# Two gated networks end by halves of their tiles, and a channel scale is folded into weights in an earlier stage

## The chip, the cores and the metric

The kernel runs on the 8 cores of one Trainium2 chip, each on its own two of the 16 sequences; no core talks to another. The time is the device's, in microseconds (us), of the slowest core. TensorE multiplies and transposes, VectorE, ScalarE and GpSimd work on rows and columns, SyncE issues the DMAs. Each engine runs its instructions in order, and they wait for one another by semaphores.

## The reference

Four layers in a row, each with a residual and a layer norm behind it (post-norm), on x of 16 sequences x 256 tokens x 256 channels, in f32:

```python
x = norm(x + softmax_attention(x, Wqkv, Wproj))           # 16 heads of 16, causal
g = (x @ gate_w.T) * gate_s                               # ternary weights, 704 inner channels
u = (x @ up_w.T) * up_s
x = norm(x + (silu(g) * u @ down_w.T) * down_s)           # f0: down_s is one scale per output channel
x = norm(x + linear_attention(x, ...))                    # gated delta rule, 16 key heads, 32 value heads
x = norm(x + (gelu(x @ G.T) * (x @ U.T)) @ D.T)           # f1: 4-bit weights with a scale per 32, 2048 inner channels
norm(x) = (x - mean(x)) / sqrt(var(x) + 1e-5)             # over the 256 channels
```

## The kernel before

A core holds its 512 tokens as four tiles of 128 rows (X, 128x4x256), two for each sequence, and beside them the transposed rows in columns: XT in f32, and XT split into a rounded high part XH and the rest, the low part XL. A product in f32 precision is three matmuls, high by high, high by low, low by high.

Four functions follow each other, and all engines meet between them (a barrier): softmax_attention, gated_ffn as f0, linear_attention, gated_ffn as f1. In each, every engine has its own list of instructions.

**softmax_attention.** The order is written out by hand in steps (L144): 16 units (two sequences, eight pairs of heads each) are scored and weighed, and every engine walks through the same steps with its own functions. In weigh(j), TensorE makes the crossed scores, ScalarE the exponentials, GpSimd masks them (L207), and TensorE sums two units at a time (sums, L300), one step behind. When j is 13, the first sequence's out_project follows: TensorE projects (L339), VectorE adds the residual (L462) and takes the norm's statistics, and GpSimd makes the reciprocal root rstd (L61) between its masks of units 13 and 14. When j is 16, turn_rows turns the first sequence's normed rows. The second sequence's out_turn, out_project, turn_rows and low_rows stand at the end of the stage.

**Norm** (L27) has one set of buffers. vector_stats (L46), vector_var (L53, L56), GpSimd's root (L61), vector_rows (L68, one instruction for a tile), TensorE's transposes (L76, two for a tile), ScalarE's copies from PSUM (L85: XT and XH, one for each half of the channels), VectorE's low part XL (L93, the same). In the softmax stage it works on two tiles at a time, in the gated networks on four.

**gated_ffn.** The inner channels go in pieces of 128 (f0: 6, the last of 64; f1: 16). For each, TensorE makes gate and up (L618) and, two pieces later, adds the down product (L591) of all four tiles in PSUM banks 4 to 7; the last piece tells VectorE after two tiles and after four (down_half). f0's down weights wd lie in SBUF as loaded, and rest_of_weights and split take them apart into high and low (L546, L640). Behind the last piece:

```python
for half in range(2):
    dve.wait_ge(s["down_half"], half + 1)
    ...
    v.tensor_tensor(scaled[:, tiles, :], src, down_scale..., ALU.mult)   # L707, f0 only
    v.tensor_tensor(rows, src, rows, ALU.add)                            # L710; f1: one instruction, L712
dve.wait_ge(s["res"], 2)
```

Then comes the norm over all four tiles. f0 turns and copies its rows for the linear attention; f1 stores them by two DMAs (L579), for tiles 0 and 1 and for 2 and 3. f1 also begins with a norm (before), that of the linear attention's output, over four tiles.

Of the kernel before, what the change touches and what calls it, by code (L numbers as in the profile page):

```python
# [26 lines left out]
class Norm:  # L27


    def __init__(self, ctx, nc, name, tiles):  # L30
        def sb(what, shape):
            return ctx.enter_context(nc.sbuf_tensor(f"{name}_{what}", shape, F32))

        self.tiles = tiles
        self.stats = sb("stats", [P, tiles, 6])
        self.mv = sb("mean_var", [P, tiles, 2])
        self.var = sb("var_eps", [P, tiles])
        self.rstd = sb("rstd", [P, tiles])

        names = "var_steps rstd_done xn_done xn_turned high_kept low_kept".split()  # L40
        self.s_step, self.s_rstd, self.s_xn, self.s_turned, self.s_high, self.s_low = (ctx.enter_context(nc.semaphore(f"{name}_{n}")) for n in names)

    def vector_stats(self, nc, dve, X, u):

        for k in range(self.tiles):
            last = nc.vector.bn_stats(self.stats[:, k, :], X[:, u * self.tiles + k, :])  # L46
        last.then_inc(self.s_step, 1)

    def vector_var(self, nc, dve, u):

        dve.wait_ge(self.s_step, u * 3 + 1)
        for k in range(self.tiles):
            last = nc.vector.bn_aggr(self.mv[:, k, :], self.stats[:, k, :])  # L53
        last.then_inc(self.s_step, 1)
        dve.wait_ge(self.s_step, u * 3 + 2)
        nc.vector.tensor_scalar(self.var[:, :], self.mv[:, :, 1], LN_EPS, None, ALU.add).then_inc(self.s_step, 1)  # L56

    def gpsimd_rstd(self, nc, pool, mhalf, u):

        pool.wait_ge(self.s_step, u * 3 + 3)  # L60
        nc.gpsimd.tensor_tensor(self.rstd[:, :], self.var[:, :], mhalf[:, 0:self.tiles], ALU.pow).then_inc(self.s_rstd, 1)  # L61

    def vector_rows(self, nc, dve, X, u):

        dve.wait_ge(self.s_rstd, u + 1)
        for k in range(self.tiles):
            row = X[:, u * self.tiles + k, :]
            nc.vector.tensor_scalar(row, row, self.mv[:, k, 0:1], self.rstd[:, k:k + 1], ALU.subtract, ALU.mult).then_inc(self.s_xn, 1)  # L68

    def tensor(self, nc, pe, X, banks, ident, u, odd_even):  # L70

        for k in range(self.tiles):
            pe.wait_ge(self.s_xn, u * self.tiles + k + 1)
            for kk in range(2):
                cols = slice(kk, 256, 2) if odd_even else slice(kk * P, kk * P + P)
                last = nc.tensor.transpose(banks[kk][:, k * P:k * P + P], X[:, u * self.tiles + k, cols], ident[:, :])  # L76
# [20 lines left out]
def softmax_attention(nc, c, X, XT, XH, XL, xT, w_qkv, w_proj, NB, constants, later, s_later, packed, values):  # L97
# [11 lines left out]
    with ExitStack() as ctx:  # L109
# [18 lines left out]
        norm = Norm(ctx, nc, "sa_norm", 2)  # L128
# [46 lines left out]

        def before(what, i):
# [23 lines left out]
        def _(pool):  # L200
# [10 lines left out]
            def out_project(b):  # L211
                norm.gpsimd_rstd(nc, pool, c["mhalf"], b)

# [10 lines left out]
        def _(pe):  # L224
# [117 lines left out]
            def turn_rows(b):  # L342
                pe.wait_ge(*before("turn_rows", b))
                norm.tensor(nc, pe, X, [bank[:, k, :] for k in banks("turn_rows", b)], c["ident"], b, False)
# [11 lines left out]
        def _(act):  # L356
# [51 lines left out]
            def turn_rows(b):  # L408
                norm.scalar(nc, act, [bank[:, k, :] for k in banks("turn_rows", b)], None, XH, b)
# [9 lines left out]
        def _(dve):  # L419
# [50 lines left out]
            def low_rows(b):  # L470
                norm.vector_low(nc, dve, [bank[:, k, :] for k in banks("turn_rows", b)], XH, XL, b)
# [20 lines left out]
def gated_ffn(nc, name, c, X, XT, XH, XL, wgu, wd, scaled_by, sizes, func, gate_scale, up_scale, down_scale, odd_even, out, s_stored, ahead=None):  # L492
# [11 lines left out]
    with ExitStack() as ctx:  # L504
# [9 lines left out]
        norm = Norm(ctx, nc, name + "_norm", 4)  # L514
        names = "w_scaled w_high w_low gated upped gate_kept inter h_high h_low down down_half scaled res passed ahead_high".split()
# [4 lines left out]
        before_banks = [bank[:, 4, :], bank[:, 5, :]]  # L520
        if down_scale is not None:
            scaled = sb("down_scaled", [P, 4, 256])

# [25 lines left out]
        def _(pool):  # L549
# [22 lines left out]
            norm.gpsimd_rstd(nc, pool, c["mhalf"], 0)  # L572
# [10 lines left out]
        def _(pe):  # L583
# [14 lines left out]
            if before is not None:  # L598
                before.tensor(nc, pe, X, before_banks, c["ident"], 0, odd_even)

                pe.wait_ge(before.s_high, 2)
# [23 lines left out]
            if out is None:  # L625
                norm.tensor(nc, pe, X, tail_banks, c["ident"], 0, odd_even)

        @block.scalar
        def _(act):
# [21 lines left out]
            if before is not None:  # L651
                before.scalar(nc, act, before_banks, None, XH, 0)
# [13 lines left out]
            if out is None:  # L666
                norm.scalar(nc, act, tail_banks, XT, XH, 0)

        @block.vector
        def _(dve):  # L670
# [31 lines left out]
            for half in range(2):  # L702
                dve.wait_ge(s["down_half"], half + 1)
                tiles = slice(2 * half, 2 * half + 2)
                src, rows = bank[:, 4 + 2 * half:6 + 2 * half, 0:256], X[:, tiles, :]
                if down_scale is not None:
# [1240 lines left out]
```

## Time and profile before

| | us |
|---|---|
| median of 3 runs (777.93 to 785.49) | 778.14 |
| the profiled execution, its own time | 777.99 |
| its span, on core 6, the slowest | 776.3 |
| spans of the other cores | 770.7 to 774.4 |

| stage on core 6 | from, us |
|---|---|
| softmax_attention | 0 |
| gated_ffn f0: first activation | 77.0 |
| linear_attention: first matmul | 116.4 |
| gated_ffn f1: first statistics | 690.6 |

The page gives the busy time of each engine over the span; here the timelines of short stretches matter more. In a timeline each line is an instruction, or a run of equal ones (x2, from the first start to the last end); in brackets stands how long the engine had been idle and what released it. PEclk is TensorE's granted clock, 1.00 for 2.4 GHz and 0.50 for 1.2 GHz.

### The profile page before, as it was taken

To read this page: it belongs to the slowest core of one execution; us is meant where nothing else is said; L and a number is where in the kernel's file an instruction comes from. 1 tells how busy PE (TensorE), PEld (TensorE's weight loads), DVE (VectorE), ACT (ScalarE), POOL (GpSimd) and SP (SyncE) were. 2 spreads that over 40 slices of the span, in tenths; PEclk is the share of its full clock that TensorE was granted. 3 is DMA by queue.
4 is the path that set the end of the run, shared out by engine and by line. 5 is a ranking of instruction groups with operands and counts; after the bars stand their busy time and mean duration, and the time that the engine had idled before them with its cause. 6 is when DMAs were issued, how large, how long until landed. Compare 5 with 4: busy or idle time off the path is not lost. (4 is left out here: it accounts for less than half of the span.)

```text
span 776.3 us, 16038 instructions; the slowest of 8 cores (770.7 to 776.3 us)
## 1 busy us (share of the span) xinstructions
PE 690.5 (89%) x6185; PEld 594.7 (77%) x6185; DVE 586.6 (76%) x1094; ACT 437.9 (56%) x991; POOL 372.2 (48%) x364
## 2 busy tenths in 40 slices
PE   5995958779899999999999999999999987649995
PEld 4763747568788888888888888888888877648885
DVE  1684356789898898988989889898998963455554
ACT  1352534357767676765767766666676656324441
POOL 2341615335446565564645646457465453335440
PEclk9998986779999999999999999999999999958998
DMA  8700001422304314043140431405222000740000
GB/s 249 235 2 2 1 0 32 68 28 44 83 10 73 45 40 82 14 71 41 44 84 12 73 51 33 84 1 84 22 63 55 16 15 14 115 63 0 2 1 28
DMA packets 22987, 38.36 MB, mean 49 GB/s; under 512 B 4800, under 2 KB 11008, under 8 KB 22144
## 3 DMA queue, kind: packets, MB, share of 16 engines
q1 hardware_dynamic: 22912, 37.34, 24.4%
q8 instruction: 50, 0.82, 0.5%
q14 instruction: 25, 0.20, 0.1%
HBM read 36.74 MB, written 0.59 MB: 48 GB/s over the span
## 5 line engine op out<-in xcount | busy, mean ns | idle before, releaser
L1347 DVE SCALAR_TENSOR_TENSOR conv_out<-delta_banks,taps_head,conv_out 128x510 f32<-128x510 f32 (+2 forms) x192 | 139.5, 739 | 6.7 <-ACT conv_out L1164 4.7
L1430 DVE TENSOR_TENSOR y<-delta_banks,c_level 128x512 f16<-128x512 f32 x112 | 77.3, 690 | 27.5 <-PE delta_banks L1660 25.4
L1079 POOL TENSOR_TENSOR y_cols_low<-XT,y_cols_high 128x1024 fp32r<-128x1024 f32 x14 | 33.2, 2370 | 80.1 <-ACT y_cols_high L1188 80.1
L1374 DVE TENSOR_TENSOR delta_matrices<-delta_banks,decay 128x768 f32<-128x768 f32 x64 | 58.2, 952 | 16.5 <-PE delta_banks L1609 15.2
L1253 ACT ACTIVATE x<-delta_banks 128x512 f16<-128x512 f32 x80 | 47.6, 595 | 28.8 <-PE delta_banks L1678 28.7
L1567 PE MATMUL delta_banks<-XT_high,w_kqv_high 128*128 128x512 f32 x128 | 56.9, 445 | 5.8 <-PEq L504 3.1
L1164 ACT ACTIVATE conv_out<-delta_banks,taps_head 128x512 f32<-128x512 f32 x64 | 43.8, 685 | 29.4 <-PE delta_banks L1567 29.3
L1677 PEld LDWEIGHTS delta_banks<-y,t 128*128 128x128 f16 x640 | 44.7, 103 | 16.3 <-issue 9.5
L1359 DVE TENSOR_TENSOR_SCAN decay<-decays_spread,decay_seeds 128x256 f32<-128x256 f32 x60 | 56.1, 936 | 0.0
L1677 PE MATMUL delta_banks<-y,t 128*128 128x64 f16 x640 | 51.9, 198 | 3.5 <-DVE y L1430 3.1
L1258 ACT ACTIVATE t<-delta_banks 128x512 f16<-128x512 f32 x80 | 48.1, 602 | 11.1 <-PE delta_banks L1678 11.1
L1567 PE MATMUL delta_banks<-XT_high,w_kqv_low 128*128 128x512 f32 x128 | 52.3, 409 | 0.0
L1567 PE MATMUL delta_banks<-XT_low,w_kqv_high 128*128 128x512 f32 x128 | 52.3, 408 | 0.0
L1678 PE MATMUL delta_banks<-t,y 128*128 128x64 f16 x640 | 51.2, 197 | 0.0
L1192 ACT ACTIVATE conv_out<-conv_out 128x512 f32<-128x512 f32 x64 | 41.2, 644 | 16.4 <-DVE conv_out L1347 16.4
L1063 POOL TENSOR_TENSOR qk_squares<-conv_out 128x512 f32<-128x512 f32 x32 | 33.3, 1040 | 30.5 <-ACT conv_out L1192 30.5
L1107 POOL TENSOR_SCALAR_AFFINE_SELECT m<-delta_matrices 128x512 f16<-128x512 f32 x32 | 19.6, 637 | 57.3 <-DVE delta_matrices L1374 57.3
L1697 PE MATMUL delta_banks<-w_solved,delta_matrices 128*128 128x128 f32 x256 | 36.5, 285 | 9.9 <-DVE w_solved L1452 9.9
L1083 POOL TENSOR_TENSOR o_gain_pow<-o_gain_in,c_mhalf 128x8 f32<-128x8 f32 x16 | 26.2, 1637 | 37.9 <-DVE o_gain_in L1384 37.9
L1678 PEld LDWEIGHTS delta_banks<-t,y 128*128 128x128 f16 x640 | 43.7, 101 | 0.2
L1071 POOL TENSOR_TENSOR qk_rnorm<-qk_norm,c_mhalf 128x4 f32<-128x4 f32 x32 | 33.6, 1050 | 20.1 <-ACT qk_norm L1196 20.1
L1630 PE MATMUL delta_banks<-w_out_high,y_cols_high 128*128 128x256 f32 x128 | 38.3, 299 | 4.5 <-DVE y_cols_low L1411 3.3
(225 smaller groups left out, 2236.4 us busy)
## 6 DMA issues: line engine op xcount, KB each, us to landing
w_kqv_head<-in_w_in SPq DMA_DIRECT2D x16, 512.0 KB, 11.3
decays_spread<-decay_scratch SPq DMA_DIRECT2D x15, 512.0 KB, 10.1
w_z_head<-in_w_in SPq DMA_DIRECT2D x16, 256.0 KB, 5.9
w_out_head<-in_w_out SPq DMA_DIRECT2D x16, 256.0 KB, 10.4
up_words<-in_pg SPq DMA_DIRECT2D x1, 1024.0 KB, 9.5
up_words<-in_pu SPq DMA_DIRECT2D x1, 1024.0 KB, 12.0
up_words<-in_pd SPq DMA_DIRECT2D x1, 1024.0 KB, 15.1
delta_matrices<-in_sg SPq DMA_DIRECT2D x8, 128.0 KB, 6.0
```

Of the source, the lines that this page charges most:

```text
L1164: a.activation(cv[:, ct, :], bank[:, PB[ct], :], ACT.Copy, scale=cw[:, m % 2, ct, 3:4]).then_inc(s["conv_scaled"], 1)
L1192: a.activation(cv[:, ct, :], cv[:, ct, :], ACT.Silu).then_inc(s["silu_done"], 1)
L1253: a.activation(halves(flat(X16), lv, 0), packed(bank[:, XB[0], :], lv), ACT.Copy).then_inc(s["x_kept"], 1)
L1258: a.activation(halves(flat(T16), lv, 1), packed(bank[:, XB[1], :], lv), ACT.Copy).then_inc(s["t_kept"], 1)
L1347: v.scalar_tensor_tensor(acc[:, :, lag:256], raw[:, :, 0:256 - lag], cw[:, m % 2, ct, 3 - lag:4 - lag], acc[:, :, lag:256], ALU.mult, ALU. ...
L1359: v.tensor_tensor_scan(D[:, k, 0:256], by[:, k, :], seed[:, k, 0:256], 0.0, ALU.mult, ALU.add)
L1374: v.tensor_tensor(MP2[:, m % 3, 2 * b:2 * b + 2, part, :], bank[:, keys_bank(m, b, part), 0:384].unsqueeze(1).to_broadcast([P, 2, 384]), D ...
L1430: v.tensor_tensor(Y16[:, lv, :, :].rearrange("p g (b two s) -> p g b two s", two=2, s=1 << lv)[:, :, :, 0, :], bank[:, YB, :].rearrange("p ...
L1567: ins = t.matmul(bank[:, PB[ct], :], a[:, kk, ct * P:ct * P + P], b[:, kk, :], start=kk == 0 and k == 0, stop=kk == 1 and k == 2)
L1630: last = t.matmul(bank[:, 6 + b, tt * 256:tt * 256 + 256], rows[:, j, o:o + P], w_rows[:, j, :], start=n == 0, stop=n == 5)
L1677: t.matmul(packed(bank[:, XB[0], o:o + 64], lv), T16[:, g, blocks[k]], halves(Y, lv, 0), start=True, stop=True)
L1678: last = t.matmul(packed(bank[:, XB[1], o:o + 64], lv), Y, halves(T16[:, g, blocks[k]], lv, 1), start=True, stop=True)
```

## The change

1. Norm gets groups: buffers for each group of tiles. Its transposes write into a pair of PSUM banks, and ScalarE's copy and VectorE's low part are one instruction over both banks in place of two.
2. In f0 and f1 the norm at the end goes by two groups of two tiles: residual, statistics and variance of the first half, then of the second, then the rows of both; GpSimd makes two roots of two columns in place of one of four. f0's transposes, copies and low parts go by halves as well.
3. f0's multiply by the channels' scale (L707) and its buffer are gone, so the residual is one instruction for a half. The scale is multiplied into the down weights wd in SBUF, by GpSimd in the softmax stage, behind the root of the first sequence.

```diff
 class Norm:
+    def tile(self, u, k):
+        return k * self.groups + u if self.strided else u * self.tiles + k
+
+    def part(self, columns, u):
+        if self.strided:
+            return columns.rearrange("p a (k g c) -> p (a k) g c", g=self.groups, c=P)[:, :, u, :]
+        n = self.tiles * P
+        return columns[:, :, u * n:u * n + n]
...
-    def scalar(self, nc, act, banks, XT, XH, u):
+    def scalar(self, nc, act, pair, XH, u, XT=None):
 
         act.wait_ge(self.s_turned, u + 1)
-        n = self.tiles * P
-        for kk in range(2):
-            for out in ((XH,) if XT is None else (XT, XH)):
-                last = nc.scalar.activation(out[:, kk, u * n:u * n + n], banks[kk][:, 0:n], ACT.Copy)
-            last.then_inc(self.s_high, 1)
-
-    def vector_low(self, nc, dve, banks, XH, XL, u):
-
-        n = self.tiles * P
-        for kk in range(2):
-            dve.wait_ge(self.s_high, u * 2 + kk + 1)
-            last = nc.vector.tensor_tensor(XL[:, kk, u * n:u * n + n], banks[kk][:, 0:n], XH[:, kk, u * n:u * n + n], ALU.subtract)
-        last.then_inc(self.s_low, 1)
+        if XT is not None:
+            nc.scalar.activation(self.part(XT, u), self.turned(pair), ACT.Copy)
+        nc.scalar.activation(self.part(XH, u), self.turned(pair), ACT.Copy).then_inc(self.s_high, 1)
+
+    def vector_low(self, nc, dve, pair, XH, XL, u):
+
+        dve.wait_ge(self.s_high, u + 1)
+        nc.vector.tensor_tensor(self.part(XL, u), self.turned(pair), self.part(XH, u), ALU.subtract).then_inc(self.s_low, 1)
...
 # softmax_attention, GpSimd
             def out_project(b):
                 norm.gpsimd_rstd(nc, pool, c["mhalf"], b)
+                if b == 0:
+                    pool.wait_ge(s_later, 16 * len(later))
+                    for weights, by in to_scale:
+                        g.tensor_tensor(weights, weights, by, ALU.mult)
...
 # gated_ffn
-        norm = Norm(ctx, nc, name + "_norm", 4)
+        norm = Norm(ctx, nc, name + "_norm", 2, groups=2)
...
-        tail_banks = [bank[:, 0, :], bank[:, 1, :]]
+        tail_banks = [bank[:, 2 * u:2 * u + 2, 0:256] for u in range(2)]
...
 # gated_ffn, VectorE
             for half in range(2):
                 dve.wait_ge(s["down_half"], half + 1)
-                tiles = slice(2 * half, 2 * half + 2)
-                src, rows = bank[:, 4 + 2 * half:6 + 2 * half, 0:256], X[:, tiles, :]
-                if down_scale is not None:
-                    v.tensor_tensor(scaled[:, tiles, :], src, down_scale[:, :].unsqueeze(1).to_broadcast([P, 2, 256]), ALU.mult).then_inc(s["scaled"], 1)
-                    dve.wait_ge(s["scaled"], half + 1)
-                    src = scaled[:, tiles, :]
-                    v.tensor_tensor(rows, src, rows, ALU.add).then_inc(s["res"], 1)
-                else:
-                    v.scalar_tensor_tensor(rows, src, whole_scale, rows, ALU.mult, ALU.add).then_inc(s["res"], 1)
-            dve.wait_ge(s["res"], 2)
-            norm.vector_stats(nc, dve, X, 0)
-            norm.vector_var(nc, dve, 0)
-            norm.vector_rows(nc, dve, X, 0)
+                src, rows = bank[:, 4 + 2 * half:6 + 2 * half, 0:256], X[:, 2 * half:2 * half + 2, :]
+                v.scalar_tensor_tensor(rows, src, whole_scale, rows, ALU.mult, ALU.add).then_inc(s["res"], 1)
+                dve.wait_ge(s["res"], half + 1)
+                norm.vector_stats(nc, dve, X, half)
+                norm.vector_var(nc, dve, half)
+            for half in range(2):
+                norm.vector_rows(nc, dve, X, half)
             if out is None:
-                norm.vector_low(nc, dve, tail_banks, XH, XL, 0)
+                for half in range(2):
+                    norm.vector_low(nc, dve, tail_banks[half], XH, XL, half)
...
 # program, the last arguments of softmax_attention
-                              (a["pg"], a["pu"], a["pd"]), values)
+                              (a["pg"], a["pu"], a["pd"]), values,
+                              [(wd[:, 0:5, :], ds[:, :].unsqueeze(1).to_broadcast([P, 5, 256])), (wd[0:64, 5, :], ds[0:64, :])])
```

GpSimd's roots, TensorE's transposes and ScalarE's copies at the end of the networks run in the same way over both halves (for u in range(2)). The strided form of Norm is used nowhere in this version.

## Rows read from the trace of the kernel before

**Rows 1.** The page of core 6: its span and the spread of the cores.

```profile
span 776.3 us, 16038 instructions; the slowest of 8 cores (770.7 to 776.3 us)
```

**Rows 2.** Timeline, core 6, softmax stage: start, duration (us), instruction, idle before.

```profile
59.05 0.69 DVE L462 TENSOR_TENSOR X<-sa_banks,X 128x512 f32<-128x512 f32 x1 [1.97 <-PE sa_banks L339]
...
61.79 1.27 POOL L207 TENSOR_SCALAR_AFFINE_SELECT sa_exps<-sa_exps 128x512 f32<-128x512 f32 x2
...
61.86 1.35 DVE L68 TENSOR_SCALAR X<-X,sa_norm_mean_var,sa_norm_rstd 128x256 f32<-128x256 f32 x2 [0.40 <-POOL sa_norm_rstd L61]
...
62.71 0.99 PE L76 MATMUL sa_banks<-c_ident,X 128*128 128x128 f32 x4 [0.33 <-DVE X L68]
...
63.63 0.86 PE L300 MATMUL sa_banks<-sa_exps,sa_v_rows 128*32 128x256 f32 x16
```

**Rows 3.** Second projection, core 6, core 0; core 6 by windows (0.50 is PEclk).

```profile
67.40 3.40 PE L339 MATMUL sa_banks<-sa_w_proj,sa_out_cols 128*128 128x256 f32 x8 [0.69 <-ACT sa_out_cols L406]
...
66.97 1.99 PE L339 MATMUL sa_banks<-sa_w_proj,sa_out_cols 128*128 128x256 f32 x8 [0.69 <-ACT sa_out_cols L406]
...
68.00:69.00 1.00, 1.00 (x4) 0.79 (x3) 0.00 (x0) 0.00 (x0) 0.00 (x0) 0.50 0.00 0
```

**Rows 4.** Timeline of core 6, softmax stage: the second sequence's norm and copies.

```profile
70.83 0.69 DVE L462 TENSOR_TENSOR X<-sa_banks,X 128x512 f32<-128x512 f32 x1 [4.84 <-PE sa_banks L339]
...
72.63 0.17 DVE L56 TENSOR_SCALAR sa_norm_var_eps<-sa_norm_mean_var 128x2 f32<-128x2 f32 x1
...
72.89 0.70 POOL L61 TENSOR_TENSOR sa_norm_rstd<-sa_norm_var_eps,c_mhalf 128x2 f32<-128x2 f32 x1 [9.83 <-DVE sa_norm_var_eps L56]
...
73.62 0.73 DVE L68 TENSOR_SCALAR X<-X,sa_norm_mean_var,sa_norm_rstd 128x256 f32<-128x256 f32 x2 [0.82 <-POOL sa_norm_rstd L61]
...
74.95 0.66 ACT L85 ACTIVATE XT_high<-sa_banks 128x256 fp32r<-128x256 f32 x2 [7.61 <-PE sa_banks L76]
...
75.37 0.76 DVE L93 TENSOR_TENSOR XT_low<-sa_banks,XT_high 128x256 fp32r<-128x256 f32 x2 [1.01 <-ACT XT_high L85]
```

**Rows 5.** Timeline of core 6: end of f0 and start of the linear attention.

```profile
104.92 0.69 DVE L707 TENSOR_TENSOR f_down_scaled<-f_banks,f_ds 128x512 f32<-128x512 f32 x1 [1.55 <-PE f_banks L591]
...
110.85 1.38 DVE L68 TENSOR_SCALAR X<-X,f_norm_mean_var,f_norm_rstd 128x256 f32<-128x256 f32 x4 [1.12 <-POOL f_norm_rstd L61]
...
111.31 1.97 PE L76 MATMUL f_banks<-c_ident,X 128*128 128x128 f32 x8 [5.72 <-DVE X L68]
...
113.32 0.60 ACT L85 ACTIVATE XT<-f_banks 128x512 f32<-128x512 f32 x1 [9.37 <-PE f_banks L76]
...
115.42 0.69 DVE L93 TENSOR_TENSOR XT_low<-f_banks,XT_high 128x512 fp32r<-128x512 f32 x1 [0.29 <-ACT XT_high L85]
...
116.43 0.76 PE L1567 MATMUL delta_banks<-XT_high,w_kqv_high 128*128 128x512 f32 x1 [3.15 <-PEq L504]
```

**Rows 6.** GpSimd's groups by line and shape, whole span: busy us, mean ns, idle before.

```profile
L1048 POOL TENSOR_TENSOR w_kqv_low<-w_kqv_head,w_kqv_high 128x1024 fp32r<-128x1024 f32 x15 | 35.6, 2373 | 0.0
...
L1091 POOL TENSOR_TENSOR y_rows<-y_rows,o_gain 128x512 f32<-128x512 f32 x31 | 31.6, 1039 | 3.2 <-DVE o_gain L1388 3.2
...
L565 POOL TENSOR_TENSOR f_down_weights<-f_values,delta_matrices 128x256 f32<-128x256 fp8e4 x16 | 10.4, 647 | 0.0
...
L546 POOL TENSOR_TENSOR f_down_low<-f_wd,f_down_high 64x256 fp32r<-64x256 f32 x1 | 1.2, 1183 | 0.0
```

**Rows 7.** Timeline of core 6: start of f1.

```profile
697.26 1.08 ACT L85 ACTIVATE XT_high<-f_banks 128x512 fp32r<-128x512 f32 x2 [0.83 <-PE f_banks L76]
...
700.27 1.05 PE L618 MATMUL f_banks<-XT_low,f_gate_up_high 128*128 128x512 f32 x2
```

**Rows 8.** Timeline of core 6: end of f1.

```profile
767.58 1.41 DVE L712 SCALAR_TENSOR_TENSOR X<-f_banks,X 128x512 f32<-128x512 f32 x2 [1.42 <-PE f_banks L591]
...
772.17 1.38 DVE L68 TENSOR_SCALAR X<-X,f_norm_mean_var,f_norm_rstd 128x256 f32<-128x256 f32 x4 [1.12 <-POOL f_norm_rstd L61]
```

**Rows 9.** Core 6, window in the linear attention: busy by engine, PEclk 0.57, DMA, GB/s.

```profile
125.00:126.00 1.00, 0.30 (x1) 0.00 (x0) 0.87 (x1) 0.66 (x2) 0.06 (x1) 0.57 0.00 0
```

More of the change, by code:

```diff
@@ L66, in vector_rows, with tensor @@
         for k in range(self.tiles):
-            row = X[:, u * self.tiles + k, :]
-            nc.vector.tensor_scalar(row, row, self.mv[:, k, 0:1], self.rstd[:, k:k + 1], ALU.subtract, ALU.mult).then_inc(self.s_xn, 1)
-    def tensor(self, nc, pe, X, banks, ident, u, odd_even):
+            row = X[:, self.tile(u, k), :]
+            nc.vector.tensor_scalar(row, row, self.mv[:, u, k, 0:1], self.rstd[:, u, k:k + 1], ALU.subtract, ALU.mult).then_inc(self.s_xn, 1)
+    def tensor(self, nc, pe, X, pair, ident, u, odd_even):
+        step = self.groups * P if self.strided else P
         for k in range(self.tiles):
@@ L75, in tensor, with turned, softmax_attention @@
                 cols = slice(kk, 256, 2) if odd_even else slice(kk * P, kk * P + P)
[L76 removed]
+                last = nc.tensor.transpose(pair[:, kk, k * step:k * step + P], X[:, self.tile(u, k), cols], ident[:, :])
         last.then_inc(self.s_turned, 1)
[L79 removed]
+    def scalar(self, nc, act, pair, XH, u, XT=None):
         act.wait_ge(self.s_turned, u + 1)
[L82 to L97 removed]
+        if XT is not None:
[4 more added lines that the diff above has]
+        nc.vector.tensor_tensor(self.part(XL, u), self.turned(pair), self.part(XH, u), ALU.subtract).then_inc(self.s_low, 1)
+    def turned(self, pair):
+        return self.part(pair, 0) if self.strided else pair
+def softmax_attention(nc, c, X, XT, XH, XL, xT, w_qkv, w_proj, NB, constants, later, s_later, packed, values, to_scale):
     H = 16
@@ L127, in softmax_attention @@
         aoT = sb("out_cols", [P, 2, 256])
-        norm = Norm(ctx, nc, "sa_norm", 2)
+        norm = Norm(ctx, nc, "sa_norm", 2, groups=2)
         unpack = Unpack(ctx, nc, packed, values)
@@ L174, in banks, with rows_turned @@
             return k, k + 1
+        def rows_turned(b):
+            k = banks("turn_rows", b)[0]
+            return bank[:, k:k + 2, 0:256]
         def before(what, i):
@@ L343, in turn_rows @@
                 pe.wait_ge(*before("turn_rows", b))
-                norm.tensor(nc, pe, X, [bank[:, k, :] for k in banks("turn_rows", b)], c["ident"], b, False)
+                norm.tensor(nc, pe, X, rows_turned(b), c["ident"], b, False)
             def low_rows(b):
@@ L408, in turn_rows @@
             def turn_rows(b):
-                norm.scalar(nc, act, [bank[:, k, :] for k in banks("turn_rows", b)], None, XH, b)
+                norm.scalar(nc, act, rows_turned(b), XH, b)
             def nothing(i):
@@ L470, in low_rows @@
             def low_rows(b):
-                norm.vector_low(nc, dve, [bank[:, k, :] for k in banks("turn_rows", b)], XH, XL, b)
+                norm.vector_low(nc, dve, rows_turned(b), XH, XL, b)
             def nothing(i):
@@ L489, in _, with gated_ffn @@
             steps(score, turn, weigh, nothing, out_project, turn_rows, low_rows)
-def gated_ffn(nc, name, c, X, XT, XH, XL, wgu, wd, scaled_by, sizes, func, gate_scale, up_scale, down_scale, odd_even, out, s_stored, ahead=None):
+def gated_ffn(nc, name, c, X, XT, XH, XL, wgu, wd, scaled_by, sizes, func, gate_scale, up_scale, odd_even, out, s_stored, ahead=None):
     IT = len(sizes)
@@ L571, in _ @@
                 g.tensor_tensor(low_w, whole_w, high_w, ALU.subtract)
-            norm.gpsimd_rstd(nc, pool, c["mhalf"], 0)
+            for u in range(2):
+                norm.gpsimd_rstd(nc, pool, c["mhalf"], u)
         @block.sync
@@ L625, in _ @@
             if out is None:
-                norm.tensor(nc, pe, X, tail_banks, c["ident"], 0, odd_even)
+                for u in range(2):
+                    norm.tensor(nc, pe, X, tail_banks[u], c["ident"], u, odd_even)
         @block.scalar
@@ L666, in _ @@
             if out is None:
-                norm.scalar(nc, act, tail_banks, XT, XH, 0)
+                for u in range(2):
+                    norm.scalar(nc, act, tail_banks[u], XH, u, XT)
         @block.vector
```

34 lines of the change are left out of this document (16 added, 18 removed).

## The prediction

> **What bounds the kernel now.** I read the page first: the profiled execution has a span of 776.3 us [rows 1], its own time is 777.99 us, so 1.7 us lie around the span; the median of the three runs is 778.14 us, 0.15 us above it. I make the sum against 777.99. Most of the span is the linear attention between about 116 and 690 us, which the change leaves alone. It touches four short stretches in which one thing waits for the next: the end of the softmax stage, the end of the first gated network (f0), and the start and end of the second (f1). So I took the timeline of each engine there, and read it as a chain. All numbers are of core 6, the slowest, unless another is named.
>
> In the softmax stage the work of the second sequence ends last. TensorE's weighted sums of the last pair of units start at 63.63 us [rows 2]; behind them come, one after the other, the copy on ScalarE, a transpose, the division on VectorE, four transposes, a copy, the projection at 67.40 [rows 3], the residual at 70.83 and the norm [rows 4]. Nothing else is running, so a delay of those sums moves the end of the stage by as much. What the sums wait for are two masks on GpSimd (61.79 for 1.27, so to 63.06), and TensorE itself, which turns the first sequence's normed rows from 62.71 [rows 2]. The masks thus have about 0.55 us of slack. The end of f0 is a chain too: residual from 104.92, rows normed from 110.85, transposes from 111.31, four copies from 113.32, the last low part ending at 116.11, the next stage's first matmul at 116.43 [rows 5].
>
> **The channels' scale, moved.** Two VectorE multiplies leave f0's end, and two GpSimd multiplies (128x1280 and 64x256) go into the softmax stage, behind the first reciprocal root and ahead of the last two masks. The wait for the loads in front of them is free: VectorE passes the same wait ahead of its first residual at 59.05, and there the last event was TensorE's projection [rows 2]. No DMA is moved. Queued behind the multiplies on GpSimd are those two masks, and the sums wait for both.
>
> The trace has no such multiply. From below: a 128x512 f32 multiply takes 1.04 us and a 128x256 one 0.65 [rows 6], so 0.39 for each 256 columns more: 1.04 + 3 x 0.39 = 2.21 for 1280 columns, and 0.65 for the second, 2.9 in all. From above: the 128x1024 subtraction takes 2.37 [rows 6], 2.97 by columns for 1280, and the 64x256 one 1.18 [rows 6], 4.15 in all. Zero is excluded, since the masks stand behind them in the same queue. I take 3.1, the plain rate of the f32 multiply (1.04/512 x 1536), the same kind of operation. The masks then end at 63.06 + 3.1 = 66.16, and the sums start 2.5 us later, after the slack of 0.55; by the bounds 2.3 to 3.6.
>
> The GPSIMD Engine Reference of the Trainium skill (section 3.1) gives 4497 ns for a two-input operation over 2048 columns, against the row's 1.04 us for 512; an estimate from that page is 1536/2048 x 4.50 = 3.4 us for the two, and the sum below would end 0.3 us later by it.
>
> VectorE's normed rows of the first sequence (61.86) take 1.35 us beside the masks, and the same two of the second sequence 0.73 with GpSimd idle [rows 2, 4]. They will be held up by the long multiply too, perhaps to 65; TensorE's transposes then end by about 65.7, still ahead of the masks, so I cost this at nothing. If GpSimd is the one held up, each multiply grows, and that is in the upper bound.
>
> TensorE is idler before the sums. Its clock fell to 0.50 (1.2 GHz) in the second from 68 us after sparse work; core 6's projection took 3.40 us, core 0's, at the high level, 1.99 [rows 3]. Core 6 has paid the projection already. With the work later the fall may catch the sums and the four transposes before it as well: 0 to 1.4 us (the difference of the two projections); I take 0.4.
>
> **One copy in place of two.** At the end of the softmax stage two 128x256 copies (0.66 together from 74.95) become one 128x512, 0.60 in f0 [rows 4, 5]. The low part started at 75.37, beside the second copy, and ended at 76.13 [rows 4]. It now starts at 75.58 and takes 0.69 [rows 5], to 76.27: 0.14 lost. At the start of f1 two 128x512 copies, 1.08 us together, become one of 1024 columns; the low part now starts after the whole of it but is first read at 700.27, behind four matmuls [rows 7], so I cost this at nothing. Without that cover it would be some 0.2.
>
> **The end of f0 by halves.** The second sequence's norm in the softmax stage is the pattern of one half: residual add at 70.83, last step of the variance ending 72.80 (72.63 + 0.17), root on GpSimd 72.89 to 73.59, two rows from 73.62 for 0.73 [rows 4]. That is 1.97 us from residual to variance. The first half's residual starts at 104.92 as before [rows 5]; its variance ends at 106.89, the second half's, behind it on VectorE, at 108.86. The second down half is there by then: in f1 the two residual adds ran back to back, 1.41 us for both [rows 8]. The second root, of two columns, ends 0.09 + 0.70 later, 109.65; the first half's rows are normed under it. The second half's rows run 109.68 to 110.41, against 112.23 before (110.85 + 1.38) [rows 5].
>
> TensorE begins 0.46 us after the first row and needs 1.97 for eight transposes [rows 5], so 0.99 for four: 109.32 to 110.31, and for the second half 110.14 to about 111.15. The four copies (first at 113.32, low part of the last at 115.42, hence 2.07 for four) start at 110.35 and end at 112.42, ScalarE in turn being the limit; the last low part ends at 112.42 + 0.03 + 0.69 = 113.14 against 116.11 [rows 5]. Gain 3.0. If the first rows are held up by the root (as beside the masks, by up to 0.7) it is 2.3; if the transposes run at the high clock it is at most 3.3, since the copies follow one another.
>
> **The end of f1.** The same pattern from 767.58: variances to 771.52, root to 772.31, last rows 772.34 to 773.07, against 773.55 (772.17 + 1.38) [rows 8]. The second store goes 0.5 us earlier; the first goes earlier still, so they collide less. Bounds 0.3 to 0.6. SyncE waits for nothing new.
>
> **Sum:** + 2.5 (masks) + 0.4 (clock) + 0.15 (copies) - 3.0 (f0) - 0.5 (f1) = - 0.45. From 777.99 this is 777.5 us, no change that can be measured. With all terms at their good ends: 2.3 + 0.15 - 3.3 - 0.6 = - 1.45, 776.5; at their bad ends: 3.6 + 1.4 + 0.15 - 2.3 - 0.3 = + 2.55, 780.5.
>
> **Rivals.**
> *The multiply wins over the ends (slower).* Place: GpSimd's queue ahead of the last two masks. It decides as soon as the masks come more than about 3.5 us later than now (3.0 + 0.5 less the copies' 0.15, plus the slack of 0.55, with the clock left out), so from a price of 3.9 us for the two multiplies. For it: the 64x256 at 1.18 us and rates that rise while VectorE works [rows 6]; against it: the f32 multiplies at 1.04. At 4.15 and a clock loss of 1.4 it gives 780.5.
> *The ends win (faster).* TensorE's clock was still low for most of the second from 125 us (0.57 on the mean, 0.50 being 1.2 GHz and 1.00 being 2.4) [rows 9], some 9 us behind the next stage's first matmul at 116.43. If the shorter idle time keeps the clock up or lets it return some 4 us earlier, half of that comes back where TensorE is the limit: about 2 us, so 775.5. Against it: TensorE still idles for 3 us and more ahead of the transposes and for 2 us behind them.
> *The halves do nothing.* VectorE does the variance of half one before the second residual add, so the second half starts only at 106.89, 1.97 us behind the first. If the roots were the limit, f0 would gain only the removed multiply, 2 x 0.69 less overlap, about 0.7 us [rows 5]; that gives 779.8. Against it: the root of two columns took 0.70 and hides behind the rows.
>
> **Chances.** Forecast (776.5 to 779) 0.55; multiply wins (to 781) 0.22; ends win (775 to 776.5) 0.13; halves do nothing 0.05; none of these 0.05. The range 775.2 to 780.8 takes in all but the far ends. Even these lie within 7.8 us, the 1% that a measurement of this kernel can tell from no change: faster 0.02, same 0.95, slower 0.03.
>
> **What would show it.** Right: two multiplies on GpSimd of 2.2 to 2.6 and 0.5 to 0.7 us at about 61.8, masks ending near 66.2, sums some 2.5 us later than 63.63; from f0's residual to the next stage's first matmul 8.5 us in place of 11.5 (116.43 - 104.92); last rows in f1 5.5 us after the first residual in place of 6.0. Wrong: masks that still end near 63, or after 67; a last copy in f0 that waits for transposes; a stage between 116 and 690 us that is longer or shorter by more than 2 us for the clock's sake.

## The result, and the profile after

The changed kernel takes 786.16 us (median of 20 runs, 782.74 to 845.88) against 779.13 for the kernel before (20 runs). The ratio is 1.0077 with a 95% interval of 1.0057 to 1.0098: some 6 us slower (0.77% of 779.13). That is less than the 1% that the prediction named as the least that can be told from no change, but the interval leaves out 1, and the time lies outside the range of the prediction. Ratios and spans compare only executions in which neither half of the chip ran at a lower clock than the other, and of e5's profiled execution, in which one half did, only cores 4 to 7 are read.

The profiled execution of the changed kernel took 782.74 us. Its page, span and TensorE's clock in 40 slices:

```profile
span 781.0 us, 16036 instructions; the slowest of 8 cores (775.2 to 781.0 us)
...
PEclk9996796779999999999999999999999999968998
```

The same slices of the kernel before:

```profile
PEclk9998986779999999999999999999999999958998
```

The fourth slice (59 to 78 us) fell from 8 to 6 and the fifth from 9 to 7: end of the softmax stage and start of f0. In [rows 1] the slowest core was core 6 at 776.3 us; now it is core 1. The spans of the cores with their mean granted clock, after (the slowest, and the fastest):

```profile
core 1: 781.0 us, clock 0.925
...
core 5: 775.2 us, clock 0.942
```

**What the change does in the softmax stage.** GpSimd's timeline, core 1 (start, us, instruction, idle before and its releaser):

```profile
60.16 0.72 POOL L74 TENSOR_TENSOR sa_norm_rstd<-sa_norm_var_eps,c_mhalf 128x2 f32<-128x2 f32 x1 [3.52 <-DVE sa_norm_var_eps L69]
60.85 3.60 POOL L232 TENSOR_TENSOR f_wd<-f_wd,f_ds 128x1280 f32<-128x1280 f32 x2
64.41 1.27 POOL L223 TENSOR_SCALAR_AFFINE_SELECT sa_exps<-sa_exps 128x512 f32<-128x512 f32 x2
```

GpSimd's groups by shape split the 3.60 us (busy us, mean ns, idle before):

```profile
L232 POOL TENSOR_TENSOR f_wd<-f_wd,f_ds 128x1280 f32<-128x1280 f32 x1 | 2.9, 2877 | 0.0
L232 POOL TENSOR_TENSOR f_wd<-f_wd,f_ds 64x256 f32<-64x256 f32 x1 | 0.8, 768 | 0.0
```

The masks, which followed the root directly in [rows 2], stand behind both multiplies. VectorE's two rows, 1.35 us together in [rows 2], now take 3.69, until the multiplies end. TensorE's last sums and the second projection start at 65.73 and 70.86, and everything from the transposes at 64.02 on runs at the low clock. VectorE, then TensorE, core 1:

```profile
60.91 3.69 DVE L81 TENSOR_SCALAR X<-X,sa_norm_mean_var,sa_norm_rstd 128x256 f32<-128x256 f32 x2 [0.40 <-POOL sa_norm_rstd L74]
...
64.02 1.33 PE L90 MATMUL sa_banks<-c_ident,X 128*128 128x128 f32 x4 [2.58 <-DVE X L81]
...
65.73 1.51 PE L320 MATMUL sa_banks<-sa_exps,sa_v_rows 128*32 128x256 f32 x16 [0.39 <-POOL sa_exps L223]
...
67.74 0.69 PE L331 MATMUL sa_banks<-c_ident,sa_out_sums 128*128 128x128 f32 x2 [0.50 <-ACT sa_out_sums L420]
...
70.86 3.78 PE L359 MATMUL sa_banks<-sa_w_proj,sa_out_cols 128*128 128x256 f32 x8 [0.69 <-ACT sa_out_cols L426]
```

The sums take 1.51 us (0.86 in [rows 2]) and the projection 3.78 (1.99 on core 0 and 3.40 on core 6 in [rows 3]). The clock by windows of 1 us on core 1 (busy us of PE, PEld, DVE, ACT, POOL, then PEclk, DMA share, GB/s):

```profile
62.00:63.00 1.00, 0.00 (x0) 0.00 (x0) 1.00 (x1) 0.00 (x0) 1.00 (x1) 0.97 0.00 0
63.00:64.00 1.00, 0.00 (x0) 0.01 (x1) 1.00 (x2) 0.00 (x0) 1.00 (x2) 0.50 0.00 0
...
86.00:87.00 1.00, 1.00 (x4) 0.77 (x3) 0.00 (x0) 1.00 (x3) 0.27 (x1) 0.59 0.00 0
87.00:88.00 1.00, 1.00 (x6) 0.82 (x5) 0.22 (x1) 0.17 (x1) 0.75 (x1) 1.00 0.00 0
```

TensorE had been idle since 61.44 (2.58 us ahead of the transposes at 64.02; 0.33 in [rows 2]). The clock fell at 62.94 (a mean of 0.97 over that microsecond is 0.06 us at 0.50) and came back only at 86.8, 24 us later, when f0's matmuls had been running for 4.5 us. On six of the eight cores it stayed low without a break from about 63 to 87 us; on cores 5 and 7 from 64 or 65 to 74 or 75 and from 78 or 79 to 88 or 89. Before, cores 0, 2, 4 and 5 ran this tail at the high clock until 72 to 73 us (the other four lost it between 66 and 69), as core 0 does in this row of the kernel before:

```profile
66.00:68.00 2.00, 1.31 (x8) 0.97 (x7) 0.00 (x0) 0.60 (x1) 0.00 (x0) 1.00 0.00 0
```

**What it does at the ends of the networks.** End of f0, core 1 (the answers to [rows 5]); the first residual, then TensorE, then VectorE:

```profile
109.72 0.69 DVE L725 SCALAR_TENSOR_TENSOR X<-f_banks,X 128x512 f32<-128x512 f32 x1 [1.55 <-PE f_banks L609]
...
113.92 2.12 PE L90 MATMUL f_banks<-c_ident,X 128*128 128x128 f32 x8 [3.53 <-DVE X L81]
...
118.56 0.77 PE L1582 MATMUL delta_banks<-XT_high,w_kqv_high 128*128 128x512 f32 x1 [2.52 <-PEq L524]
...
114.46 0.73 DVE L81 TENSOR_SCALAR X<-X,f_norm_mean_var,f_norm_rstd 128x256 f32<-128x256 f32 x2 [0.27 <-POOL f_norm_rstd L74]
...
117.20 0.69 DVE L103 TENSOR_TENSOR XT_low<-f_banks,XT_high 128x512 fp32r<-128x512 f32 x1 [0.42 <-ACT XT_high L98]
```

The first residual starts at 109.72. From there to the end of the last low part it is 117.89 - 109.72 = 8.17 us, against 116.11 - 104.92 = 11.19 in [rows 5]: 3.0 us gained. From the last low part to the next stage's first matmul it is 0.67 us, against 0.32: 0.35 given back. (Both are the same on all eight cores, within 0.01 us.)

End of f1, core 1 (the answers to [rows 8]):

```profile
773.05 0.69 DVE L725 SCALAR_TENSOR_TENSOR X<-f_banks,X 128x512 f32<-128x512 f32 x1 [1.41 <-PE f_banks L609]
...
777.79 0.74 DVE L81 TENSOR_SCALAR X<-X,f_norm_mean_var,f_norm_rstd 128x256 f32<-128x256 f32 x2 [0.26 <-POOL f_norm_rstd L74]
```

From the first residual to the last rows it is 5.48 us against 5.97: 0.5 gained.

**Where the time went, on all cores.** From the timelines of all eight cores of the two profiled executions:

| stage, mean of eight cores | before | after | change |
|---|---|---|---|
| masks of the last two units start | 61.1 | 64.7 | +3.5 |
| last sums start | 63.0 | 66.0 | +3.0 |
| last sums to f0's first matmul | 13.8 | 16.5 | +2.7 |
| f0's last down product to the next stage's first matmul | 10.83 | 8.16 | -2.7 |
| linear attention, first matmul to f1's first statistics | 572.2 | 573.7 | +1.5 |
| f1's first residual to last rows | 5.97 | 5.48 | -0.5 |
| span | 773.7 | 777.5 | +3.9 |

Up to the start of f0, 5.7 us are lost; the ends gain 3.2; the rest is the linear attention, whose instructions the change leaves alone. But the time is that of the slowest core. Taken over the timed executions, single cores differ as follows. The experiments below stand beside them, and the number of executions is in brackets. The median and the share of late cores are taken over all cores of these executions; ± is the 95% interval of the mean. The ratio is against the executions of the kernel before that ran beside each set. These have medians of 778.9 us (beside after), 779.0 (e1 to e4) and 779.2 (e5 to e7), so the rows can be compared; the row "before" is of those beside e1 to e4.

| kernel (executions) | median core, us | slowest core, mean, us | slowest less the eight's median, us | cores over 5 us above the median core | ratio of the time, 95% interval |
|---|---|---|---|---|---|
| before (25) | 774.3 | 777.7 | 3.6 ± 0.8 | 2% | |
| after (16) | 777.6 | 784.2 | 6.6 ± 1.1 | 14% | 1.0077 (1.0057 to 1.0098) |
| e1_scale_behind_masks (11) | 770.7 | 776.6 | 5.9 ± 1.7 | 15% | 0.9983 (0.9958 to 1.0007) |
| e2_scale_only (12) | 777.9 | 782.1 | 4.2 ± 1.1 | 2% | 1.0056 (1.0032 to 1.0079) |
| e3_tensor_kept_busy (10) | 776.2 | 779.6 | 3.4 ± 1.7 | 6% | 1.0018 (0.9989 to 1.0047) |
| e4_late_scale_and_filler (5) | 767.2 | 771.2 | 4.3 ± 1.0 | 7% | 0.9908 (0.9877 to 0.9939) |
| e5_filler_in_softmax_too (3) | 766.5 | 769.2 | 3.0 ± 3.1 | 0% | 0.9900 (0.9864 to 0.9935) |
| e6_scale_only_behind_masks (12) | 773.0 | 776.6 | 3.9 ± 1.5 | 3% | 0.9998 (0.9976 to 1.0019) |
| e7_halves_and_a_delay (11) | 772.3 | 777.2 | 4.9 ± 2.1 | 3% | 1.0000 (0.9974 to 1.0026) |

So of the 6.5 us by which the slowest core is later (784.2 - 777.7), 3.5 are what the middle of an execution's eight cores loses on the mean (3.3 by the medians in the table), and 3.0 come because the slowest of the eight now stands 6.6 us above their median instead of 3.6.

### The profile page after: what moved, and what is told of

Read it like the earlier page. It is cut to its first block and busy times, and to the rows that moved or that the text cites. A ratio compares the mean times of both kernels' runs of the same rounds, so it can differ in the third digit from the quotient of the medians.

```text
span 781.0 us, 16036 instructions; the slowest of 8 cores (775.2 to 781.0 us)
## 1 busy us (share of the span) xinstructions
PE 697.3 (89%) x6185; PEld 599.2 (77%) x6185; DVE 589.5 (75%) x1091; ACT 437.8 (56%) x988; POOL 377.3 (48%) x368
## 5 line engine op out<-in xcount | busy, mean ns | idle before, releaser
L1389 DVE TENSOR_TENSOR delta_matrices<-delta_banks,decay 128x768 f32<-128x768 f32 x64 | 58.2, 953 | 16.5 <-PE delta_banks L1624 15.2
L1207 ACT ACTIVATE conv_out<-conv_out 128x512 f32<-128x512 f32 x64 | 41.2, 644 | 16.5 <-DVE conv_out L1362 16.5
```

What stands on the lines that cost most here:

```text
L1207: a.activation(cv[:, ct, :], cv[:, ct, :], ACT.Silu).then_inc(s["silu_done"], 1)
L1389: v.tensor_tensor(MP2[:, m % 3, 2 * b:2 * b + 2, part, :], bank[:, keys_bank(m, b, part), 0:384].unsqueeze(1).to_broadcast([P, 2, 384]), D ...
```

## The experiments

**e1: the multiplies moved behind the last masks,** everything else as changed:

```diff
             def out_project(b):
-                norm.gpsimd_rstd(nc, pool, c["mhalf"], b)
-                if b == 0:
+                if b == 1:
                     pool.wait_ge(s_later, 16 * len(later))
                     for weights, by in to_scale:
                         g.tensor_tensor(weights, weights, by, ALU.mult)
+                norm.gpsimd_rstd(nc, pool, c["mhalf"], b)
```

> The changed kernel, with the two multiplies of GpSimd moved from ahead of the last two masks to behind them (ahead of the second sequence's root, where GpSimd idles for some 10 us). Theory 1 (the multiplies ahead of the masks, and the fall of TensorE's clock that they bring, are the whole loss): the last sums start at about 63 us and the first gated network's first matmul comes at 75 to 79 us as before, not at 82 to 83; the two ends keep their gains of 2.7 and 0.5 us; so about 3 us faster than before, ratio 0.995 to 0.998. Rival (the new ends of the networks shift the linear attention to a worse clock): the softmax stage ends early, but the linear attention stays at 574 to 578 us on most cores and the time is no better than before, ratio 1.000 to 1.005.

GpSimd's timeline, core 4:

```profile
61.46 1.27 POOL L223 TENSOR_SCALAR_AFFINE_SELECT sa_exps<-sa_exps 128x512 f32<-128x512 f32 x2
62.70 3.62 POOL L231 TENSOR_TENSOR f_wd<-f_wd,f_ds 128x1280 f32<-128x1280 f32 x2
...
72.81 0.70 POOL L74 TENSOR_TENSOR sa_norm_rstd<-sa_norm_var_eps,c_mhalf 128x2 f32<-128x2 f32 x1 [6.49 <-DVE sa_norm_var_eps L69]
```

The multiplies cost as much as ahead of the masks (3.62 us against 3.60), but 6.49 us of idle GpSimd still follow them. The sums start at 63.30 there and take 0.86 us. f0 starts at 75.2 to 78.4 us on the cores (81.7 to 83.4 with the multiplies ahead), both ends keep their gains (8.16 and 5.47 us), and the median core is at 770.7: 6.9 us better than after, 3.6 better than before. So the place of the multiplies, and not their work, costs the 5.7 us up to f0. Yet the time is that of before (0.9983), because the slowest core did not follow. In the profiled execution seven cores lie at 769.3 to 771.5 us and one at 776.3 (the slowest, and another core of the same die):

```profile
core 0: 776.3 us, clock 0.933
core 1: 770.0 us, clock 0.942
```

Core 0 took 578.3 us in the linear attention, the others 571.1 to 574.0, and by its mean clock it spent 2 x (1 - 0.933) x 776.3 = 104 us at 1.2 GHz, where the others spent 86 to 93. On core 0 the windows show the low clock from 628 to 642 us too, where the others are low for half as long or not at all.

**e2: the move alone.** The kernel before, with the multiplies in the softmax stage ahead of the masks, and f0's multiply (L707) gone:

```diff
             def out_project(b):
                 norm.gpsimd_rstd(nc, pool, c["mhalf"], b)
+                if b == 0:
+                    pool.wait_ge(s_later, 16 * len(later))
+                    for weights, by in to_scale:
+                        g.tensor_tensor(weights, weights, by, ALU.mult)
...
-            gated_ffn(nc, "f0", c, X, XT, XH, XL, wgu, wd, None, [P] * 5 + [64], ACT.Silu, gs, us, ds, False, None, None,
+            gated_ffn(nc, "f0", c, X, XT, XH, XL, wgu, wd, None, [P] * 5 + [64], ACT.Silu, gs, us, None, False, None, None,
```

> The kernel before with one part of the change alone: the two multiplies ahead of the last two masks, and VectorE's multiply at the end of the first gated network gone. Norms and ends as before. Theory 1: the last sums start near 66 us, the first gated network's first matmul at 82 to 83 us, the end of that network 1.3 us shorter; in all 4 to 7 us slower than before, ratio 1.005 to 1.009. Rival: the multiplies cost less than the multiply that they replace plus 1 us, ratio 0.998 to 1.002.

f0 starts at 81.7 to 82.6 us, as late as after, and the ratio is 1.0056. f0's last down product to the next matmul takes 9.49 us: 1.34 less than before (10.83). The full change has 8.16. So of the 2.67 us that the end of f0 gains, half comes from the multiply that is gone (two of 0.69 us in [rows 5]) and half from the halves with their merged copies. The spread of the cores stays as before (4.2 us, 2%), although this profile, too, has cores with much low clock:

```profile
core 0: 781.3 us, clock 0.925
...
core 6: 774.3 us, clock 0.937
```

**e3: TensorE kept busy while the masks are late.** The changed kernel, with 14 transposes ahead of the first sequence's and 2 ahead of the last sums:

```diff
             def sums(g):
+                if g == 7:
+                    fill(2)
...
             def turn_rows(b):
+                if b == 0:
+                    pe.wait_ge(*before("out_turn", 1))
+                    fill(14)
```

> The changed kernel with 16 more transposes of the identity on TensorE, which nothing reads, in its wait for the late rows and masks (14 ahead of the first sequence's transposes, 2 ahead of the last sums). The masks stay as late. Theory 1, its second half (about 2.3 us of the loss in the softmax stage are the clock's fall, 2.5 us the masks): the last sums still start near 66 us, but run in 0.9 us in place of 1.5, and from them to the first gated network's first matmul it takes 13 to 15 us in place of 16.6; 2 us faster than the changed kernel, ratio to before 1.003 to 1.006. Rival (the clock falls anyway, and only the masks count): as the changed kernel, 16.6 us and 1.006 to 1.010.

The masks are as late as after (sums at 65.5 to 66.5). On cores 2 and 5 the clock stayed up and the tail was short; on the others it fell at 65 to 67 us all the same. The sums and the second projection, core 2:

```profile
65.45 0.86 PE L326 MATMUL sa_banks<-sa_exps,sa_v_rows 128*32 128x256 f32 x16 [0.42 <-POOL sa_exps L223]
...
69.22 1.99 PE L365 MATMUL sa_banks<-sa_w_proj,sa_out_cols 128*128 128x256 f32 x8 [0.69 <-ACT sa_out_cols L435]
```

and core 3:

```profile
66.55 1.34 PE L326 MATMUL sa_banks<-sa_exps,sa_v_rows 128*32 128x256 f32 x16
...
71.48 3.78 PE L365 MATMUL sa_banks<-sa_w_proj,sa_out_cols 128*128 128x256 f32 x8 [0.69 <-ACT sa_out_cols L435]
```

From the sums to f0's first matmul cores 2 and 5 need 13.1 and 13.5 us, the others 15.7 to 16.4; before it was 12.9 on the cores with the high clock. This splits the loss up to f0: about 3 us are the late masks, which these two cores still pay, and about 3 us are the clock, which they do not. The ratio comes down from 1.0077 to 1.0018 (1.003 to 1.006 was expected, and the interval reaches into that). Of the 4.6 us by which the slowest core is earlier than after, 1.4 are the median core; the rest is the spread, 3.4 us in place of 6.6, although f0 ends by halves as in the changed kernel (8.18 us).

**e4: late multiplies, and TensorE kept busy at the end of f0.** e1, with 20 transposes behind f0's last down product and 14 behind the transposes of the rows:

```diff
             if out is None:
+                for _ in range(20):
+                    t.transpose(bank[:, 0, 256:256 + P], c["ident"][:, :], c["ident"][:, :])
                 for u in range(2):
                     norm.tensor(nc, pe, X, tail_banks[u], c["ident"], u, odd_even)
+                for _ in range(14):
+                    t.transpose(bank[:, 4, 256:256 + P], c["ident"][:, :], c["ident"][:, :])
```

> The kernel of the first run here (multiplies behind the masks) with transposes of the identity on TensorE that nothing reads, at the end of the first gated network: 20 behind its last down product and 14 behind the transposes of the rows. Theory 1 with the clock: the clock stays at 1.00 over the end of the network, the linear attention's first 14 to 16 us (first matmul to first product of keys) take 11 to 13.8 on all cores, the linear attention is 571 us or less on all cores and the time 2 to 4 us below that of the first run, ratio 0.990 to 0.995. Rival (the clock falls or returns by other things than this idle time): as the first run.

The ratio is 0.9908 (0.9877 to 0.9939), so this version beats both kernels; against e1 the median core gains 3.5 us and the slowest 5.4. One microsecond on core 6, first e1 (the first column after the length is TensorE's busy time, the 0.50 its clock):

```profile
112.00:113.00 1.00, 0.00 (x0) 0.00 (x0) 0.69 (x2) 0.32 (x1) 0.00 (x0) 0.50 0.00 0
```

then e4, where the clock is 1.00 from the end of f0 until 122 to 128 us:

```profile
112.00:113.00 1.00, 0.55 (x6) 0.31 (x3) 0.69 (x1) 0.14 (x1) 0.00 (x0) 1.00 0.00 0
```

The end of f0 takes 7.81 us (8.16 in e1), and the linear attention 565.1 to 571.8 us on the cores (571.1 to 578.3 in e1). The Trainium skill (TensorE: Matmul & The Clock Gate, Part 1) has the array gated to 1.2 GHz when idle, puts the price of the ramp at under 1% of a typical kernel's span, and advises against fitting a count of slow matmuls. e1's row agrees with the first (busy 0.00, clock 0.50). e4 against e1 is 0.9908/0.9983, 0.75%: within that bound, and as large as the whole effect of the change.

**e5: the same in the softmax tail as well.** e4, with 39 more transposes at five places there (two of them, behind and ahead of the second sequence's transposes):

```diff
             def turn_rows(b):
                 pe.wait_ge(*before("turn_rows", b))
+                if b:
+                    fill(16)
                 norm.tensor(nc, pe, X, rows_turned(b), c["ident"], b, False)
+                if b:
+                    fill(12)
```

> The kernel of the fourth run (multiplies behind the masks, idle transposes at the end of the first gated network) with 39 more idle transposes at the end of the softmax stage: 3 ahead of the last turn of the sums, 4 ahead of the second sequence's transposes, 4 ahead of its projection, 16 ahead of the transposes of its rows, 12 behind them. Clock theory: from the last sums to the first gated network's first matmul takes 13 us on all cores, in place of 13 to 15, and that network runs its first 6 us faster; 1 to 3 us below the fourth run, ratio 0.985 to 0.990. Rival (the idle transposes keep TensorE late where its clock is low anyway): as the fourth run or 1 to 2 us slower.

The ratio is 0.9900 (0.9864 to 0.9935, from three executions): no different from e4 that these runs can tell. The profile shows that the transposes did in the tail what was expected of them, on cores 4 to 7: the clock is 1.00 until 76 us, the second projection takes 1.99 us, and f0's first matmul comes 13.0 us behind the last sums on all four (13.0 to 15.1 on the cores of e4). Core 4:

```profile
66.88 1.99 PE L370 MATMUL sa_banks<-sa_w_proj,sa_out_cols 128*128 128x256 f32 x8 [0.25 <-ACT sa_out_cols L441]
```

**e6: the move alone, behind the masks.** e2, with the multiplies placed as in e1; no halves:

```diff
             def out_project(b):
-                norm.gpsimd_rstd(nc, pool, c["mhalf"], b)
-                if b == 0:
+                if b == 1:
                     pool.wait_ge(s_later, 16 * len(later))
                     for weights, by in to_scale:
                         g.tensor_tensor(weights, weights, by, ALU.mult)
+                norm.gpsimd_rstd(nc, pool, c["mhalf"], b)
```

> The kernel before with the channels' scale alone: the two multiplies of GpSimd behind the last two masks, VectorE's multiply at the end of the first gated network gone; all norms and ends as before. Of the mean core: softmax stage as before, end of that network 1.3 us shorter, so 1.3 us faster. Theory A of the spread (in the changed kernel and in the first run the slowest core lies 6 to 7 us above the median core and every seventh core lies 5 us above it, in the kernel before 3.6 us and one in fifty, and this comes with the halves): here the spread is that of the kernel before, 3 to 4.5 us, ratio 0.997 to 0.999. Theory B (it comes with the scale's new place, or with any change of the start): 6 us and more, ratio 1.000 to 1.004.

The median core is 1.3 us better than before (773.0 against 774.3), which is what e2 showed at the end of f0 for the multiply that is gone. The spread is that of before: 3.9 us, 3%. The wide spread is thus seen in two kernels that end by halves (after: 6.6; e1: 5.9), and not in the two that have the move alone (e2: 4.2; e6: 3.9). But the halves do not bring it by themselves: e3 has them too, with nothing added behind the start of f0, and a spread of 3.4. And the intervals of e1 and e6 overlap.

**e7: e1, with a delay in its place.** Two additions on VectorE whose result nobody reads, ahead of f0's last low part:

```diff
                 for half in range(2):
+                    if half:
+                        for k in range(2):
+                            v.tensor_tensor(h[:, k, :], gact[:, 0, :], gact[:, 0, :], ALU.add)
                     norm.vector_low(nc, dve, tail_banks[half], XH, XL, half)
```

> The first run's kernel (multiplies behind the masks, halves) with two additions of 128x512 on VectorE, which nothing reads, ahead of the last low part at the end of the first gated network: its end is 1.2 to 1.4 us longer, about as long as with the whole norm. If the spread of the cores hangs on when the linear attention starts after that network's last matmul: the slowest core comes back to 3 to 4.5 us above the median core, and the time stays at the first run's or falls, ratio 0.996 to 0.999, in spite of the delay. If it hangs on the halves in another way: 6 us as in the first run, and 1.3 us slower than it, ratio 0.999 to 1.002.

The end of f0 takes 8.95 us (8.16 in e1), so the additions delay it by 0.8 and not by the 1.2 to 1.4 expected. The median core is 1.6 us worse than e1, but the time is not measurably so (1.0000 against 0.9983, overlapping intervals). The share of late cores fell from 15% to 3%. The spread, 4.9 us, cannot be told from e1's 5.9 nor from that of before, and the ratio is the one expected if the spread hangs on the halves in another way. So this run settles nothing about the spread. Its profiled execution has the widest spread of all, with 581.0 us in the linear attention on core 4 and 566.3 on core 0:

```profile
core 0: 766.0 us, clock 0.951
...
core 4: 780.7 us, clock 0.922
```

## Why the prediction was wrong, and where it was right

**The multiplies on GpSimd: right in mechanism, 0.5 us too small.** 3.60 us against 3.1, inside the bounds of 2.9 and 4.15. The larger one runs at 2877/1280 = 2.25 ns a column, the multiply of [rows 6] at 2.03 (1039/512). The 64x256 one costs 0.77, near the 128x256 row (0.65) and far from the 64x256 subtraction (1.18). The estimate from the GPSIMD Engine Reference of the Trainium skill (section 3.1), 3.4 us, came nearer. The slack of 0.5 us was right: the masks start 3.5 us later on the mean of the cores, the sums 3.0.

**VectorE's held rows: right, and not free.** They ran until the end of the multiplies (64.60), as the prediction said ("perhaps to 65"), and TensorE's transposes ended before the masks. The SBUF — State Buffer page of the Trainium skill (section "Who interferes with whom") says that GpSimd and some VectorE operations take a shared pair of ports by turns and for the whole instruction; the two rows of 3.69 us agree, the second ending at 64.60, 0.15 us behind the second multiply. The prediction put this at nothing because the transposes still end ahead of the masks. But TensorE, which waits for those rows, now idles 2.58 us in place of 0.33, and on all eight cores its clock fell within that gap.

**The clock: the term that failed.** The prediction took 0.4 us, from 0 to 1.4. It was reckoned on core 6, which ran its projection at the low clock already [rows 3], and it took in only the sums and four transposes. From the sums to f0's first matmul core 6 went from 14.4 to 16.6, 2.2 us more, of which 0.15 was foreseen for the copies. Cores 0, 2, 4 and 5 went from 12.9 to 16.2 and more (three of them to 16.6), 3.3 to 3.7 us, because they had come through this tail at the high clock. On the mean of the eight cores it is 2.7, so 2.5 for the clock in place of 0.4. e3 shows the cause: with the same late masks, two cores whose clock stayed up lost 0.2 and 0.6 us here (13.1 and 13.5 against 12.9).

**The sum on one core: the second step that failed.** By its own steps core 6 should have gone from 776.3 to 775.9. It went to 777.3, and that is not the time. The time is the slowest of eight cores; core 1, at 773.0 before, became the slowest with 781.0. It started f0 4.4 us later (82.3 against 77.9) and took 8.6 us more in the linear attention (577.7 against 569.1). The prediction had no term for the spread of the cores, and the spread is nearly half of the loss (3.0 of 6.5 us). The clock of the cores goes with it: 2 x (1 - 0.925) x 781.0 = 117 us at 1.2 GHz on core 1, 2 x (1 - 0.942) x 775.2 = 90 us on core 5, which is 5.8 us faster. Over all profiled cores read here (68 of nine executions) the linear attention's time goes with the low clock inside it, from 37.6 us low and 565.9 us in all (e5, core 6) to 84.2 and 581.0 (e7, core 4), by some 0.33 us for each us at 1.2 GHz. The prediction had named a stage between 116 and 690 us that is longer by more than 2 us as a sign that it was wrong; on core 1 it was.

**The end of f0: right to the row.** 3.0 us at the last low part, 2.7 at the next matmul. The 0.35 us that got lost where the engines meet wasn't foreseen. It comes with the halves (0.66 to 0.69 us in every kernel that has them, 0.32 in before, e2 and e6); why the meeting takes longer stays open.

**The end of f1: right.** 0.5 us.

**The merged copies: right.** From the end of the second sequence's transposes to the end of the last low part it is 1.36 us after and 1.21 before, on every core: 0.15 lost. e2 and e6, without the merged copies, have 1.21.

**The rivals.** "The multiply wins over the ends" named the right place and sign, but it was priced at 780.5 with a clock loss of at most 1.4. Its condition also mixes two delays: 3.5 us is about what the sums may lose (3.0 + 0.5 - 0.15 = 3.35), while the masks may come 3.9 us later, as its price for the multiplies says. With the measured 3.0 and 2.7 up to f0 and -3.2 at the ends it gives +2.5 on the mean core, and the linear attention's +1.5 and the spread come on top. "The halves do nothing" fell (e2 against the full change: 1.33 us from them). "The ends win" fell for this kernel: the clock came back no earlier after f0, some 9 us behind the linear attention's first matmul on six cores (on four before) and 3 on two. e4 shows that what it hoped for is there to be had, by other means.

**What stays open.** Why a core now and then has more of the low clock in the linear attention, about every seventh one in after and in e1, and with that 3.0 of the 6.5 us. It is shown that the slow cores have it, that e2 and e6, without the halves, have about the spread of before, and that e3, with them, has it too. That it hangs on the moment at which the stage starts is not shown: e7 was to test it and could not tell.

## What to carry to other kernels

Work put into an in-order queue ahead of the last feeder of a chain costs its delay, and then the clock that TensorE loses while it waits; the same work behind that feeder, where the engine idles anyway, was free (e1, e6). Where a stage ends in a chain of other engines, price TensorE's clock on every core, above all on those that still run it at the high level, and say what the slowest of the cores will be, not what one core will do. Transposes that nobody reads, put into TensorE's idle time at such an end, gave 0.75% here (e4 against e1).

## What the runs showed of the hardware beyond that

- The low clock lasted 24 us from 62.94 (core 1), and its last 4.5 us lay in f0's matmuls, which began at 82.35. It fell 1.5 us into a gap of 2.58 us in TensorE's work (1.1 to 2.2 us into it on the eight cores). With 14 transposes put into that gap (e3) it stayed up until 74 and 75 us on two cores, and on the other six it fell at 65 to 67.
- A GpSimd multiply over 64 partitions and 256 columns took 0.77 us, where one over 128 partitions and 256 columns, with an 8-bit input, took 0.65 [rows 6]: half the partitions bought nothing here.
- The same program differs by 14.7 us between cores of one chip in one execution (e7: 766.0 to 780.7), and the order of the cores follows their mean granted clock (0.951 to 0.922).
